# Six matmuls of a blank tile on TensorE ahead of the first projection of a two-block perceiver kernel

## The chip, the cores and the metric

The kernel runs on one NeuronCore of one Trainium2 chip. The metric is device time in microseconds (us) of one launch; lower is better. The engines are TensorE (PE in the profile; its weight loads have a row of their own, PEld), VectorE (DVE), ScalarE (ACT), GpSimd (POOL) and SyncE (SP), which here only issues DMAs.

## The reference, cut to what matters

`x` is (2, 64, 256), `ctx_1024` is (2, 1024, 256), all float32. Six residual steps follow one another, each on a layer norm of `x`:

```python
x = x + L0_xattn(ctx_1024, layernorm(x))   # 16 query heads, 4 key/value heads of 64, RMS norm of q and k
x = x + L0_attn(layernorm(x))              # scan along the sequence, then a feed-forward of 512
x = x + L0_ffn(layernorm(x))               # 8 experts of 128, best two
x = x + L1_xattn(layernorm(x), ctx_1024, ctx_1024)   # 16 heads of 16
x = x + L1_attn(layernorm(x))              # one head of 256, own activation before the softmax
x = x + L1_ffn(layernorm(x))               # shared expert and 16 experts of 128, best two
```

The first work of all, and the only part that the change touches, is the projection of the context inside the first step:

```python
k = (inputs @ wk.T).reshape(B, S_kv, HK, D)      # inputs = ctx_1024
v = (inputs @ wv.T).reshape(B, S_kv, HK, D)
k = rmsnorm(k, k_norm_w)
```

## The kernel before, in words

Each engine has a program of its own, written out by hand in order; semaphores tie them together. Nothing reorders them.

**Loads.** SP issues them in one queue (line 270): `x`, the joint key and value weight `wkv0`, the context's first chunk in two halves, the constants, then chunk 1, `wq0`, chunks 2 and 3, and the rest. A chunk is 512 of the 2,048 context rows, stored with features on the partitions.

**The first projection.** Context and weight are each split into a high part (a copy rounded to fp32r, by ACT, lines 857 to 861 and 815) and a low part (the difference to the float32 value, by DVE at line 1000, for some pieces by POOL at line 335). `kv_mm(i)` (line 362, its matmuls at line 385) makes the keys and values of 128 context rows: high by high, high by low, low by high, two matmuls of 512 columns each, into bank i mod 4 of PSUM. There are 16 such tiles. `kv_mm(i)` for i of 4 or more waits until tile i - 4 has been read out (semaphores `kn0` and `v0`). ACT squares the keys (line 778) and copies the values (line 780), DVE sums the squares (line 1007), POOL raises the sums to the power -0.5 (line 327), DVE scales the keys (line 1016, semaphore `kn0`), and TensorE turns them (`k_turn`, line 436).

**TensorE's order at the start** is `kv_mm(0)` without its low part, the transposition of the first layer norm (`turn`, line 446), the low part of `kv_mm(0)`, `kv_mm(1)` to `kv_mm(3)`, the query projection from `wq0` (`linear`, line 588, eight matmul rows), then `kv_mm(4)` to `kv_mm(15)` with `k_turn` and the query's transpositions (`q_turn`, line 456) between them, and then the attention (lines 475 and 515). POOL has between its powers the low parts of chunk 3 (line 335) and four powers for the query's norm (line 346). DVE begins with the layer norm of `x` (line 969), which waits for the load of `x`.

**The helper** `keep_warm(n, src)` (line 579) issues n matmuls of 128x128 by 128x256 float32 from `src` into bank 0, whose result nobody reads. The kernel before has one call of it, at line 742, in the last attention, with n = 5 and the tile `oT`. The profile shows two rows for each float32 matmul.

**The tile `decays`** (128x256 float32) is written by DVE late in the first block (lines 1145 and 1147) and read by the scan after that. Before that point nothing reads or writes it.

Of the kernel before, what the change touches and what calls it, by code (L numbers as in the profile page):

```python
# [78 lines left out]
def build(nc, t):  # L79

    with ExitStack() as ctx:
        known = {}

        def sem(name):

            if name not in known:
                known[name] = nc.alloc_semaphore(name=name)
            return known[name]
# [13 lines left out]
        def new(name, shape, dt=F32):  # L102
            return place(name, shape, dt, region(4 * int(np.prod(shape[1:]))))
# [71 lines left out]
        decays = new("decays", [P, KT, B, T])  # L175
# [20 lines left out]
        def kv_bank(i):  # L196

            return banks[i % 4]
# [49 lines left out]
        def s_(name, n=1):  # L248

            if name not in small:  # L250
                small[name] = (sum(k for _, k in small.values()), n)
                assert sum(k for _, k in small.values()) <= 400
            at, n = small[name]
            return sm[:, at:at + n]
# [8 lines left out]
        def loaded(eng, name):  # L263
            eng.wait_ge(sem("dma_" + name), 16)
# [96 lines left out]
        def _(pe):  # L361
            def kv_mm(i, low=None):


                c = i // 4
                if not low and (i == 2 or i % 4 == 0):
                    pe.wait_ge(sem("ctx_hi"), {0: 1, 2: 2}.get(i, c + 2))
                if i == 0 and not low:
                    pe.wait_ge(sem("wkv_split0"), 1)
                if i >= 4:  # L370
                    pe.wait_ge(sem("kn0"), i - 3)
                    pe.wait_ge(sem("v0"), i - 3)
                sl = slice(i * P, (i + 1) * P)
                parts = [(ctx_hi, wkv_hi[0]), (ctx_hi, wkv_lo[0]), (ctx_lo, wkv_hi[0])]
                for n, (a, w) in enumerate(parts):
                    if low is not None and low != (n == 2):
                        continue
                    if n == 1 and i == 0:
                        pe.wait_ge(sem("wkv_split0"), 2)
                    if n == 2 and i % 4 == 0 and c < 3:  # L380
                        pe.wait_ge(sem("ctx_lo_dve"), c + 1)
                    if n == 2 and i in (2, 12, 14):
                        pe.wait_ge(sem("ctx_lo_pool"), {2: 1, 12: 2, 14: 3}[i])
                    for k in range(KT):
                        mm = pe.matmul(kv_bank(i)[:], a[:, k, sl], w[:, k, :],  # L385
                                       start=(n == 0 and k == 0), stop=(n == 2 and k == KT - 1))
                if low is not False:
                    mm.then_inc(sem("kv_mm0"), 1)
# [51 lines left out]
            def turn(name, src, dst_ps):  # L440

                pe.wait_ge(sem("turn_in"), nth(TURNS, name))
                if name == "lnA":
                    loaded(pe, "consts")
                for k in range(KT):
                    mm = pe.transpose(dst_ps[:, k * P:(k + 1) * P], src[:, k * P:(k + 1) * P], ident)
                mm.then_inc(sem("turned"), 1)
# [131 lines left out]
            def keep_warm(n, src):  # L579


                for _ in range(n):
                    pe.matmul(banks[0][:, 0:D], src[:, 0:P], src, start=True, stop=True)

            def linear(out, lhs, rhs, n):

                for k in range(n):
                    mm = pe.matmul(out, lhs(k), rhs(k), start=(k == 0), stop=(k == n - 1))  # L588
                return mm

            kv_mm(0, False)
            turn("lnA", zn, bank_a)
            kv_mm(0, True)
# [5 lines left out]
            for n in range(2):  # L599
                mm = linear(W1_[:, n * 512:(n + 1) * 512], lambda k: zT[:, k, :],  # L600
                            lambda k: wq0[:, k, n * 512:(n + 1) * 512], KT)
# [35 lines left out]
            for j in range(FF // P):  # L637
                mm = linear((bank_b, bank_c)[j // 2][:, (j % 2) * P:(j % 2 + 1) * P],
                            lambda k: fc[:, k, j * P:(j + 1) * P], lambda k: zT[:, k, :], KT)
                if j % 2 == 1:  # L640
                    mm.then_inc(sem("ff_h"), 1)
            loaded(pe, "proj")
            for k in range(FF // P):
                if k % 2 == 0:
# [9 lines left out]
            pe.wait_ge(sem("kept"), nth(KEPT, "lnC"))  # L654
            loaded(pe, "rw0")
            linear(bank_b[:, 0:E0], lambda k: zT[:, k, :], lambda k: rw0[:, k, :],
                   KT).then_inc(sem("router_mm"), 1)
            loaded(pe, "w1")
# [299 lines left out]
        def _(dve):  # L958
# [8 lines left out]
            def layer_norm(name, src, meanwhile=None):  # L967

                link(dve.bn_stats(s_("bn", 6), src))
                link(dve.bn_aggr(s_(name + "_mv", 2), s_("bn", 6)))  # L970
                dve.tensor_scalar(s_(name + "_ve"), s_(name + "_mv", 2)[:, 1:2], LN_EPS, None,  # L971
                                  ALU.add).then_inc(sem("var"), 1)
                if meanwhile is not None:
                    meanwhile()
                dve.wait_ge(sem("root"), nth(ROOTS, name))
                ins = dve.tensor_scalar(zn[:], src, s_(name + "_mv", 2)[:, 0:1], s_(name + "_rs"),
                                        ALU.subtract, ALU.mult)
                if name == "lnB":
                    link(ins)
                else:  # L980
                    then(dve, ins, "turn_in", nth(TURNS, name))
# [124 lines left out]
                low(ctx_lo[:, :, sl], ctx_raw[:, c, :, 0:n], ctx_hi[:, :, sl], "ctx_lo_dve")  # L1106


            loaded(dve, "x")
            layer_norm("lnA", xs[:])  # L1110
            dve.wait_ge(sem("wkv_split0"), 1)
# [257 lines left out]
```

## Time and profile before

| | us |
|---|---|
| median of 3 runs | 216.13 |
| lowest and highest | 215.3 and 216.4 |
| the profiled execution, its own time | 215.41 |
| its span, first to last instruction | 213.5 |
| PE busy | 191.2 (90%) |
| DVE busy | 133.0 (62%) |
| ACT busy | 111.2 (52%) |
| POOL busy | 31.5 (15%) |

The span leaves 1.9 us of the execution's own time around it. A row of the timeline gives the start of a piece of work in us from the start of the span, its length, its engine, its line and what it makes from what; in square brackets stands how long the engine had been idle before, and who released it. Matmul rows overlap one another, so the pace of TensorE is read from start to start.

### The profile page before, as it was taken

What the parts mean: (1) busy time and instruction counts of PE and PEld (TensorE: products, weight loads), DVE (VectorE), ACT (ScalarE), POOL (GpSimd) and SP (SyncE); (2) the same over time, 40 slices, a digit from 0 to 9 for tenths busy, and PEclk for the clock granted to TensorE, in tenths of its full rate; (3) what the DMA queues carried; (4) which work ended last, traced back from release to release, by engine and by line L of the source; (5) the groups of instructions that cost most, each with busy time, mean ns of one, the idle gap of its engine ahead of it and who ended that gap; (6) DMA issues with size and microseconds to landing.
All of it is one profiled execution on the core that took longest, in us unless ns stands there. A gap on an engine that the chain in (4) does not pass through costs nothing.

```text
span 213.5 us, 4419 instructions
## 1 busy us (share of the span) xinstructions
PE 191.2 (90%) x1738; PEld 141.0 (66%) x1738; DVE 133.0 (62%) x290; ACT 111.2 (52%) x227; POOL 31.5 (15%) x39
## 2 busy tenths in 40 slices
PE   0799999979999999999999998999997875889993
PEld 0576888544555556789897894465665753679991
DVE  2563685579676764155346636988996353577774
ACT  2654676789676763044264377888886213022220
POOL 1239995620000000021010100000000010100000
PEclk9999999999999999999999999999999999999999
DMA  6998000000000000490000001993006500000000
GB/s 183 393 416 326 0 0 6 0 0 3 0 3 0 3 0 3 160 426 6 0 0 3 3 0 28 427 425 158 3 3 196 225 0 0 3 2 0 0 3 25
DMA packets 4035, 18.32 MB, mean 86 GB/s; under 512 B 808, under 2 KB 1712, under 8 KB 2992
## 3 DMA queue, kind: packets, MB, share of 16 engines
q1 hardware_dynamic: 4016, 18.05, 21.9%
q8 instruction: 14, 0.23, 0.4%
q14 instruction: 5, 0.04, 0.1%
HBM read 17.91 MB, written 0.13 MB: 85 GB/s over the span
## 4 chain that ended last, share of the span: by engine, by line
PE 74%; DVE 10%; issue 7%; ACT 5%; DMA 2%; POOLq 0%; POOL 0%; SPq 0%; DVEq 0%
PE bank L385 12%; PE bank L515 7%; PE wide L475 7%; PE bank L588 6%; PE bank L550 6%; PE wide L494 6%; PE bank L403 5%; PE bank L420 5%; PE wide L588 4%; DVE nmx L1024 3%; PE bank L765 3%; PE bank L557 3%; ACT prob L822 2%; DMA wkv_raw<-in_wkv 2%; DVE pt L1051 2%
## 5 line engine op out<-in xcount | busy, mean ns | idle before, releaser
L1024 DVE TENSOR_REDUCE nmx<-wide 128x1 f32<-128x1024 f32 x32 | 39.1, 1223 | 13.5 <-PE wide L475 7.9
L822 ACT ACTIVATE prob<-wide,nmx 128x1024 f32<-128x1024 f32 x32 | 35.7, 1114 | 5.4 <-DVE nmx L1024 4.8
L515 PEld LDWEIGHTS bank<-consts,prob 64*128 64x128 f32 x512 | 20.3, 138 | 22.4 <-issue 20.7
L832 ACT ACTIVATE pt<-bank 128x512 f32<-128x512 f32 x32 | 19.1, 598 | 13.1 <-PE bank L515 12.9
L515 PE MATMUL bank<-consts,prob 64*128 64x64 f32 x512 | 22.0, 225 | 3.5 <-DVE pt L1051 2.6
L319 POOL TENSOR_TENSOR sm<-sm,half 128x1 f32<-128x1 f32 x8 | 4.4, 553 | 138.9 <-DVE sm L971 133.5
L1051 DVE COPY pt<-bank 128x512 f32<-128x512 f32 x32 | 21.8, 683 | 3.8 <-PE bank L515 3.7
L475 PE MATMUL wide<-kT,qT 64*128 64x512 f32 x64 | 18.1, 641 | 1.4 <-ACT prob L822 0.8
L588 PEld LDWEIGHTS bank<-zT,wgu 128*128 128x128 f32 x136 | 17.5, 192 | 2.1 <-issue 1.4
L588 PE MATMUL bank<-zT,wgu 128*128 128x128 f32 x136 | 18.0, 276 | 0.8 <-DVE hid L1273 0.8
L494 PE MATMUL wide<-kT,qT 64*128 64x512 f32 x64 | 17.8, 636 | 0.2 <-ACT prob L822 0.2
L385 PE MATMUL bank<-wkv_hi,ctx_hi 128*128 128x512 f32 x32 | 12.0, 458 | 6.7 <-ACT ctx_hi L861 6.7
L327 POOL TENSOR_TENSOR krs<-kss,half 128x4 f32<-128x4 f32 x16 | 16.1, 1009 | 9.3 <-DVE kss L1007 9.3
L550 PE MATMUL bank<-pt,vals 128*64 128x256 f32 x128 | 16.5, 386 | 0.0
L953 ACT ACTIVATE hid<-bank 128x128 f32<-128x128 f32 x17 | 4.7, 278 | 17.7 <-PE bank L588 17.7
L1007 DVE TENSOR_REDUCE kss<-ksq 128x4 f32<-128x260 f32 x16 | 6.7, 421 | 10.8 <-ACT ksq L778 10.6
L793 ACT ACTIVATE kT<-bank,cols 128x512 f32<-128x512 f32 x8 | 5.5, 688 | 12.5 <-PE bank L403 12.5
L802 ACT ACTIVATE vals<-bank 128x256 f32<-128x256 f32 x16 | 6.1, 384 | 11.1 <-PE bank L420 11.1
L385 PEld LDWEIGHTS bank<-wkv_hi,ctx_hi 128*128 128x128 f32 x32 | 5.9, 206 | 7.8 <-ACT ctx_hi L861 6.7
L385 PE MATMUL bank<-wkv_lo,ctx_hi 128*128 128x512 f32 x32 | 10.9, 424 | 0.0
L778 ACT ACTIVATE ksq<-bank 128x256 f32<-128x256 f32 x16 | 6.2, 384 | 9.0 <-PE bank L385 8.9
L765 PE MATMUL bank<-wdn,hid 128*128 128x256 f32 x34 | 10.1, 384 | 0.7 <-DVE acc L1286 0.7
(192 smaller groups left out, 336.2 us busy)
## 6 DMA issues: line engine op xcount, KB each, us to landing
wgu<-in_wgu SPq DMA_DIRECT2D x1, 2304.0 KB, 15.9
wdn<-in_wdn SPq DMA_DIRECT2D x1, 2176.0 KB, 8.7
w<-in_w SPq DMA_DIRECT2D x2, 1024.0 KB, 7.5
wgu<-in_wgu SPq DMA_DIRECT2D x1, 2048.0 KB, 10.8
ctx_raw<-in_ctxT SPq DMA_DIRECT2D x3, 512.0 KB, 8.1
wq<-in_wq SPq DMA_DIRECT2D x1, 1024.0 KB, 7.3
wo<-in_wo SPq DMA_DIRECT2D x1, 1024.0 KB, 12.2
watt<-in_watt SPq DMA_DIRECT2D x1, 1024.0 KB, 4.8
```

The source lines that it names most:

```text
L327: pool.tensor_tensor(krs[:, i % 2], kss[:, i % 2], half[:, 0:4], ALU.pow).then_inc(sem("krs"), 1)
L385: mm = pe.matmul(kv_bank(i)[:], a[:, k, sl], w[:, k, :], start=(n == 0 and k == 0), stop=(n == 2 and k == KT - 1))
L475: mm = pe.matmul(scores(0, i)[:, c * 512:(c + 1) * 512], qT0[at:at + 64, b, 2 * r:2 * r + 2, :], kT0[at:at + 64, pair, b * S + c * 512:b * ...
L494: mm = pe.matmul(scores(1, i)[:, c * 512:(c + 1) * 512], qT1[at:at + 64, b, KT * c + ft, 2 * (j % 2):2 * (j % 2) + 2], kT1[at:at + 64, ft, ...
L515: mm = pe.transpose(tr_ps[x][:, kt * T:(kt + 1) * T], prob[at, i % 3, kt * P:(kt + 1) * P], ident[at, at])
L550: mm = pe.matmul(pv_ps[g % 2][64 * j:64 * j + 64, 0:256], v[:, (2 * hf + j) * D0:(2 * hf + j + 1) * D0], pt[:, (2 * g + j) % 4, kt, :], st ...
L588: mm = pe.matmul(out, lhs(k), rhs(k), start=(k == 0), stop=(k == n - 1))
L765: pe.matmul(banks[2 + m % 2][:, 0:D], hid[:, m % 2, 1, :], wdn[:, m, :], start=True, stop=True).then_inc(sem("exp_dn"), 1)
L822: act.activation(prob[:, i % 3], scores(l, i)[:], ACT.Exp, bias=nmx[:, l, i:i + 1], accum_out=sums[:, l, i:i + 1]).then_inc(sem(f"exp{l}"), 1)
L832: act.activation(pt_half(i, 0), tr_ps[0][:].rearrange("p (k q) -> p k q", k=NKEY), ACT.Copy).then_inc(sem(f"pt_even{l}"), 1)
L1024: dve.tensor_reduce(nmx[:, l, i:i + 1], scores(l, i)[:], AX.X, ALU.max, negate=True).then_inc(sem(f"nmx{l}"), 1)
L1051: dve.tensor_copy(pt_half(i, 1), tr_ps[1][:].rearrange("p (k q) -> p k q", k=NKEY)).then_inc(sem(f"pt_odd{l}"), 1)
```

## The change

DVE sets the tile `decays` to zero as its first instruction and raises a new semaphore, `blank`. TensorE waits for that semaphore and then runs `keep_warm` with n = 6 on this tile, ahead of `kv_mm(0)`. `decays_flat` is the tile as 128x256. Bank 0, into which the six matmuls write, is the bank of `kv_mm(0)`, whose first matmul overwrites it (`start`).

```diff
+            decays_flat = decays[:].rearrange("p k b t -> p (k b t)")
+
             def linear(out, lhs, rhs, n):
...
+            pe.wait_ge(sem("blank"), 1)
+            keep_warm(6, decays_flat)
             kv_mm(0, False)
             turn("lnA", zn, bank_a)
             kv_mm(0, True)
...
+            dve.memset(decays[:].rearrange("p k b t -> p (k b t)"), 0.0).then_inc(sem("blank"), 1)
             loaded(dve, "x")
             layer_norm("lnA", xs[:])
             dve.wait_ge(sem("wkv_split0"), 1)
```

TensorE's order at the head of its program before (line 385 is `kv_mm`, line 446 the transposition of the first layer norm; in brackets the semaphores that an instruction waits for):

```order
L360 UNCONDITIONAL_BRANCH [waits barrier_Pool_Activation_PE_DVE_SP_release]
L385 MATMUL bank<-wkv_hi_51,ctx_hi 128x512 [waits wkv_split0,ctx_hi]
L385 MATMUL bank<-wkv_hi_51,ctx_hi 128x512
L385 MATMUL bank<-wkv_lo_53,ctx_hi 128x512 [waits wkv_split0]
L385 MATMUL bank<-wkv_lo_53,ctx_hi 128x512
L446 MATMUL wide<-consts,zn 128x128 [waits dma_consts,turn_in]
```

and the same place in the changed kernel:

```order
L360 UNCONDITIONAL_BRANCH [waits barrier_Pool_Activation_PE_DVE_SP_release]
L583 MATMUL bank<-decays 128x256 [waits blank]
L583 MATMUL bank<-decays 128x256 x5
L385 MATMUL bank<-wkv_hi_51,ctx_hi 128x512 [waits wkv_split0,ctx_hi]
L385 MATMUL bank<-wkv_hi_51,ctx_hi 128x512
L385 MATMUL bank<-wkv_lo_53,ctx_hi 128x512 [waits wkv_split0]
```

Six float32 matmuls stand ahead of the first projection, behind a wait for `blank` alone; what follows them keeps its order and its waits.

DVE's head in the changed kernel (line numbers are 4 or 5 higher there than before; `BN_STATS` to the first `TENSOR_SCALAR` are the layer norm of `x`):

```order
L961 UNCONDITIONAL_BRANCH [waits barrier_Pool_Activation_PE_DVE_SP_release]
L1113 MEMSET decays 128x256
L973 BN_STATS sm<-xs 128x6 [waits dma_x]
L974 BN_AGGR sm<-sm 128x2 [waits dve_link]
L975 TENSOR_SCALAR sm<-sm 128x1 [waits dve_link]
```

The memset stands ahead of the wait for the load of `x` and waits for nothing but the start of the program; the rest of DVE's order is as before.

## Rows read from the trace of the kernel before

**Rows 1.** The profile page: the granted clock of TensorE in 40 slices.

```profile
PEclk9999999999999999999999999999999999999999
```

**Rows 2.** The chain that ended last, in order of time, 1 to 40 us: start, length, work.

```profile
1.18 3.84 DMA wkv_raw<-in_wkv
5.04 1.06 ACT wkv_hi L857
6.09 0.53 ACT ctx_hi L861
6.66 2.08 PE bank L385 x4
8.74 0.43 PE wide L446 x2
9.16 5.86 PE bank L385 x20
15.02 3.43 PE wide L588 x8
...
20.27 2.77 PE bank L385 x12
...
39.05 0.38 ACT ksq L778
```

**Rows 3.** The timeline of PE, 6 to 15 us.

```profile
6.66 1.22 PE L385 MATMUL bank<-wkv_hi,ctx_hi 128*128 128x512 f32 x2 [6.66 <-ACT ctx_hi L861]
7.68 1.05 PE L385 MATMUL bank<-wkv_lo,ctx_hi 128*128 128x512 f32 x2
...
10.67 1.05 PE L385 MATMUL bank<-wkv_lo,ctx_hi 128*128 128x512 f32 x2
11.52 0.76 PE L385 MATMUL bank<-wkv_hi,ctx_lo 128*128 128x512 f32 x2
12.12 0.62 PE L385 MATMUL bank<-wkv_hi,ctx_hi 128*128 128x512 f32 x2
12.58 0.63 PE L385 MATMUL bank<-wkv_lo,ctx_hi 128*128 128x512 f32 x2
...
14.86 0.59 PE L588 MATMUL wide<-wq,zT 128*128 128x512 f32 x1
```

**Rows 4.** The timeline of all engines, 0 to 9 us: what starts early, and two low parts.

```profile
0.73 0.11 POOL L312 MEMSET ksq<- 128x8 f32 x1 [0.29 <-POOLq L1360]
...
2.86 0.43 DVE L969 BATCH_NORM_STATS2 sm<-xs 128x6 f32<-128x256 f32 x1 [2.86 <-DMA xs<-in_x]
...
6.20 1.23 DVE L1000 TENSOR_TENSOR wkv_lo<-wkv_raw,wkv_hi 128x1024 fp32r<-128x1024 f32 x1 [1.35 <-ACT wkv_hi L857]
...
7.34 0.68 DVE L1000 TENSOR_TENSOR ctx_lo<-ctx_raw,ctx_hi 128x512 fp32r<-128x512 f32 x1
```

**Rows 5.** Lines 1145 and 583: minimum, median, maximum in ns, first and last start.

```profile
L1145 DVE COPY decays<-sm x1: 283/283/283, 87.6 to 87.6; 128x256 f32<-128x256 f32 x1
...
L583 PE MATMUL bank<-oT x10: 379/379/379, 181.4 to 183.4; 128*128 128x256 f32 x10
```

**Rows 6.** The timeline of PE, 177 to 184.5 us, around the call of the helper before.

```profile
177.31 0.68 PE L588 MATMUL wide<-wide 128*128 128x128 f32 x4
180.19 0.33 PE L736 MATMUL wide<-consts,att 128*128 128x128 f32 x1 [2.20 <-ACT att L944]
180.90 0.70 PE L739 MATMUL wide<-att_v_sb,att 128*128 128x256 f32 x2 [0.38 <-DVE att L1251]
181.44 2.32 PE L583 MATMUL bank<-oT 128*128 128x256 f32 x10
```

**Rows 7.** DMA issues: KB each, us from issue to landing (for several, the median).

```profile
ctx_raw<-in_ctxT SPq DMA_DIRECT2D x3, 512.0 KB, 8.1
wq<-in_wq SPq DMA_DIRECT2D x1, 1024.0 KB, 7.3
```

**Rows 8.** The timeline of SP, two of its issues.

```profile
4.07 0.43 SPq L270 DMA_DIRECT2D wq<-in_wq  x1
4.54 1.16 SPq L270 DMA_DIRECT2D ctx_raw<-in_ctxT  x2
```

**Rows 9.** The timeline of POOL, 15 to 32 us: powers, with low parts between.

```profile
15.93 1.99 POOL L327 TENSOR_TENSOR krs<-kss,half 128x4 f32<-128x4 f32 x2 [1.68 <-DVE kss L1007]
17.88 2.53 POOL L335 TENSOR_TENSOR ctx_lo<-ctx_raw,ctx_hi 128x512 fp32r<-128x512 f32 x2
20.79 1.01 POOL L327 TENSOR_TENSOR krs<-kss,half 128x4 f32<-128x4 f32 x1 [0.38 <-DVE kss L1007]
```

**Rows 10.** The timeline of ACT, DVE and PE: chunk 2's high part, two scaled keys, two starts.

```profile
12.86 1.06 ACT L815 ACTIVATE ctx_hi<-ctx_raw 128x1024 fp32r<-128x1024 f32 x1
...
29.82 0.42 DVE L1016 TENSOR_TENSOR kn<-bank,krs 128x256 f32<-128x256 f32 x1 [0.27 <-POOL krs L327]
...
31.12 0.62 PE L385 MATMUL bank<-wkv_hi,ctx_hi 128*128 128x512 f32 x2
```

## The prediction, as put on record before any run of the changed kernel

> **What bounds the kernel now.** I read the granted clock first. The page shows TensorE at its full level, 2.4 GHz, in every slice from the first on [rows 1]. So I checked it against the pace of one kind of work that does not change: the fp32r matmuls of 512 columns of the first projection [rows 3]. From 10.67 to 11.52 two of them took 0.85 us, 0.43 each, which is 512 columns at 1.2 GHz. From 12.12 to 12.58 two took 0.46 us, 0.23 each, the pace of 2.4 GHz with a little on top. The pace changed at about 11.8. Where page and rows differ I go by the rows: until then TensorE was on its lower level. Ahead of that it had done nothing for 6.66 us, and then worked for 5.1 us.
>
> Second, the chain that ended last [rows 2]. A load of weights, two ACT copies, and from 6.66 on TensorE without a break: 4 matmuls, the two transpositions, 20 matmuls, the query projection, and so on to 39.05. So in the first 40 us TensorE sets the end, and the slow stretch lies on that path. Third, what else runs beside it: POOL's powers and low parts [rows 9], which come close to setting the pace after 16 us.
>
> **The change part by part.** *The memset.* DVE's first work starts at 2.86 because it waits for `x`; POOL, released by the same start of the program, works at 0.73 [rows 4]. A copy of the same tile took 0.28 us [rows 5], so the memset is over by 0.73 + 0.28 = 1.0 at the latest, 1.8 us before DVE has anything else to do. Cost: nothing.
>
> *The six matmuls.* The existing call shows two rows for each, ten starts from 181.4 to 183.4, so 2.0 / 9 = 0.22 us a row at the full level [rows 5]. Twelve rows take 2.7 us at that level and 5.3 us at half of it. With the first row at about 1.3 (the memset's end and 0.25 us more, as from the end of DVE's low part of the weight, 6.20 + 1.23 = 7.43, to the matmul at 7.68 that waited for it [rows 3, 4]), they end between 4.0 and 6.6. The first projection cannot start before 6.66, when ACT's high part of the context is there [rows 3]. So they lie wholly inside idle time. If they ended somewhat late, the first pair would move by that, but the next pair waits for that low part and starts at 7.68 whatever the clock; there are 0.5 us in hand.
>
> *The clock.* Before, 5.1 us lay between the start of TensorE's work and the change of pace. The same 5.1 us from 1.3 is 6.4, just ahead of the first projection. It need not be the same in every run: the three runs go from 215.3 to 216.4, and the profiled one, 215.41, is 0.7 below the median of 216.13. If all of that came from a later change of pace, at half a us lost for each us later, the rise would come up to 2 us later, at 8.4, and 0.35 us (half of 7.68 to 8.4) of the following gain would be lost.
>
> *What the faster start is worth on TensorE.* From the second pair at 7.68 to the query projection at 14.86 lie 7.18 us [rows 3]. In it are 22 matmuls of 512 columns and two transpositions. At the full level twelve such matmuls take 2.77 us [rows 2], 0.231 each: 22 x 0.231 = 5.08, and the transpositions half of 0.43, 0.22: 5.30. TensorE gains 7.18 - 5.30 = 1.88 us, and the query projection starts at 12.98. Its weight, issued at 4.07, lands 7.3 us later, at 11.4 [rows 7, 8], so it is there. The first pair gains nothing, for the reason above.
>
> The Trainium skill gives a rule for this sum ("TensorE: Matmul & The Clock Gate", "HAM oscillation"): the loss is the throttled time times one less the ratio of the clocks. By it the 5.1 us would be worth 2.6 us, and the time 212.8. The rows give less, since part of the slow stretch waits for DVE anyway. The same page (Part 1) names the two clock levels and says that activity releases the lower one.
>
> *What is late next.* Not all of the 1.88 can be kept, as POOL does not move with TensorE. Tile 12 of the projection needs the scaled keys of tile 8, done at 29.82 + 0.42 = 30.24, and started at 31.12: 0.88 us in hand [rows 10]. Those keys hang on POOL, which from 15.93 on has work without a break but for 0.38 us before 20.79 [rows 9]. That row of work starts when DVE has done chunk 2's low part, and that follows ACT's high part at 12.86 [rows 10]. ACT could take it up as soon as the chunk is there: issued at 4.54, with 8.1 us to land (the middle one of the three), so 12.64 [rows 7, 8]: 0.22 us earlier, no more. POOL therefore can be earlier by 0.22 + 0.38 = 0.60, and tile 12 by 0.60 + 0.88 = 1.48. I take **1.5 us** as the gain. The ends: 0.9 if POOL does not move at all, 1.9 if it never holds TensorE up. I take the middle value, because its three terms are rows. A rise of the clock at 8.4 still leaves 1.5 on TensorE, so the cap hides it.
>
> After tile 12 TensorE is the slower of the two again, and what follows to 213.5 starts from its results or from ACT's and DVE's answers to them; the late weights are issued on TensorE's progress. So the gain is kept to the end.
>
> **The sum.** Profiled execution 215.41, less 1.5: **213.9 us**. It stands against a median of 216.13, so the median should fall by 2.2: the changed kernel no longer depends on when exactly the clock rises, as long as it does so by about 8, and the runs of before that lost more by it gain more.
>
> **Rivals.** *A: a blank tile does not count.* All operands are zero, and whatever releases the clock may look at what the array does. Then TensorE changes pace where it did before, and the time is 215.4 to 216.1, no change. For it: no row here shows a matmul of zeros; the existing call uses `oT`, which holds data. Against: the clock cannot be seen to depend on data in any row either. The Trainium skill ("TensorE: Matmul & The Clock Gate", Part 1) says of another limiter, one of the peak current, that all-zero operands do not trip it. No run here shows that, and if the release of the clock worked likewise, it would be this rival's time.
>
> *B: the clock falls back in the pause.* If it rises early, say at 5, the blanks end soon after, and TensorE idles to 6.66 and again from 7.1 to 7.68; the lower level might return, and the kernel would lose most of the gain: 215 to 216, no change. Against it: from 178.0 to 180.19 TensorE idled for 2.20 us, did one transposition, idled for 0.38, and the helper's rows after that still went at 0.22 [rows 5, 6]. That pause is longer.
>
> *C: slower, by an overrun.* TensorE works in order, so the first projection cannot start before the last blank. If the blanks begin late and stay at the lower level all the time without raising it, they end at their start plus 5.3, and the second pair is pushed beyond 7.68 as soon as the blanks begin after about 1.9. If the memset ran only beside the layer norm, at 2.9, they would end at 8.4, and the second pair would start at 8.9 instead of 7.68: 1.2 us more, 216.6 from the profiled run's 215.4. Against the late start speaks POOL at 0.73 [rows 4]. It also needs the rivals' missing release, as with the clock raised the overrun pays itself back.
>
> **How the numbers follow.** A measurement of this kernel can tell about 0.5% from no change, 1.1 us, so faster means under 215.05. The forecast with its bounds (gain 0.9 to 1.9, and half a us of scatter) has 0.77 and lies at 213.1 to 214.8. A has 0.12, B 0.06, C 0.05. Faster is the forecast, 0.77; same is A and B, 0.18; slower is C, 0.05. The range, 213.1 to 215.4, leaves out C, half of B and A above its lowest value, about 2 in 10.
>
> **What would show it.** In the profile after, twelve rows of line 583 from about 1.3, ending before 6.7; the clock risen by the first projection, so that pairs of line 385 follow one another at 0.46 and not 0.85 between 7.7 and 11.5; the query projection at 13.0 and not 14.86; chunk 2's high part on ACT after a wait for its load; tile 12 waiting for DVE's key scaling; the first 39 us shorter by 1.5. The prediction is wrong if the pairs still take 0.85 after 8.5 (A or B; blanks that speed up midway tell B from A), if the second pair starts after 7.8 (C), or if the shift of 13.0 does not arrive at 39.

## The result, and the profile after

The changed kernel takes 215.36 us, the median of 22 runs (213.78 to 216.58), against 216.09 for 22 runs of the kernel before. The ratio is 0.9966, with a 95% interval of 0.995 to 0.9982: faster by 0.3% or 0.7 us, less than the 0.5% that the prediction called faster, and a third of the 2.2 us that it gave between the medians. A second set of 12 runs gave 216.0 against 215.76, ratio 0.9988 (0.9961 to 1.0016): no difference that can be told, as the ratio (it is not simply that of the two medians) and the medians point opposite ways.

The profiled execution took 214.25 us, its span 212.3. Its timeline of PE at the start (start, length, work; in brackets the idle time before and who ended it):

```profile
1.19 2.93 PE L583 MATMUL bank<-decays 128*128 128x256 f32 x6 [1.19 <-DVE decays L1113]
3.91 1.55 PE L583 MATMUL bank<-decays 128*128 128x256 f32 x6
...
7.11 0.73 PE L385 MATMUL bank<-wkv_hi,ctx_hi 128*128 128x512 f32 x2 [1.65 <-ACT ctx_hi L865]
...
7.92 0.73 PE L385 MATMUL bank<-wkv_lo,ctx_hi 128*128 128x512 f32 x2
...
10.56 0.63 PE L385 MATMUL bank<-wkv_hi,ctx_hi 128*128 128x512 f32 x2
11.03 0.61 PE L385 MATMUL bank<-wkv_lo,ctx_hi 128*128 128x512 f32 x2
...
13.30 3.59 PE L590 MATMUL wide<-wq,zT 128*128 128x512 f32 x8
```

Against [rows 3]: the first six rows of the blanks run from 1.19 to the next start at 3.91, 2.72 us, and the next six take 1.55, so the pace doubled during the blanks, at about 4. A pair of the projection goes at 0.47 (10.56 to 11.03) where it went at 0.85. The query projection starts at 13.30 instead of 14.86. The chain that ended last, in order of time:

```profile
1.18 4.28 DMA wkv_raw<-in_wkv
5.48 1.06 ACT wkv_hi L861
...
13.46 3.43 PE wide L590 x8
...
37.90 0.38 ACT ksq L782
```

Against [rows 2]: the weight landed 0.44 us later than in the profile of before (4.28 against 3.84), and the end of the projection is 1.15 us earlier, 37.90 against 39.05. What the prediction called late next is there too, from the timelines of ACT, POOL, DVE and PE:

```profile
12.99 1.06 ACT L819 ACTIVATE ctx_hi<-ctx_raw 128x1024 fp32r<-128x1024 f32 x1 [1.57 <-DMA ctx_raw<-in_ctxT]
...
20.52 1.01 POOL L327 TENSOR_TENSOR krs<-kss,half 128x4 f32<-128x4 f32 x1
...
29.36 0.43 DVE L1020 TENSOR_TENSOR kn<-bank,krs 128x256 f32<-128x256 f32 x1 [0.60 <-POOL krs L327]
...
29.89 0.70 PE L385 MATMUL bank<-wkv_hi,ctx_hi 128*128 128x512 f32 x2
```

ACT waits 1.57 us for chunk 2; POOL's gap of 0.38 before that power is gone [rows 9]; tile 12 starts at 29.89, 0.1 behind the keys that it needs (29.79), where it had 0.88 in hand [rows 10].

So in this execution the start went as forecast in kind; the end of the projection gained 1.15 us where 1.5 was forecast. What the runs have beside it shows in the mean granted clock of each. The profile prints the full level for all that lies ahead of the first rise [rows 1], so a mean below 0.995 means that the clock fell again after its rise (the short stretch behind TensorE's last work counts up to 0.004). All runs of both kernels that list it:

| mean clock | kernel before: runs, median | changed kernel: runs, median |
|---|---|---|
| 0.995 and more | 43, 215.86 us | 7, 214.34 us |
| 0.988 to 0.992 | 49, 215.86 us | 21, 215.74 us |
| 0.98 to 0.984 | none | 6, 216.33 us |

Where the clock stays up, the changed kernel's median is 1.5 us below that of the kernel before. In 27 of its 34 runs it falls, and there, by the medians, the gain is gone. So far this is only a difference between groups of runs; the experiments look for its cause.

### The profile page after: what moved, and what is told of

Same layout as the page of the kernel before. It is cut to its first block, busy times and chain, and to the rows that moved or that the text cites. A ratio compares the mean times of both kernels' runs of the same rounds, so it can differ in the third digit from the quotient of the medians.

```text
span 212.3 us, 4444 instructions
## 1 busy us (share of the span) xinstructions
PE 193.8 (91%) x1750; PEld 142.3 (67%) x1750; DVE 132.8 (63%) x291; ACT 110.9 (52%) x227; POOL 31.5 (15%) x39
## 4 chain that ended last, share of the span: by engine, by line
PE 74%; DVE 10%; issue 7%; ACT 5%; DMA 2%; POOLq 0%; POOL 0%; SPq 0%; DVEq 0%
PE bank L385 10%; PE bank L515 7%; PE wide L475 7%; PE bank L590 7%; PE bank L550 6%; PE wide L494 6%; PE bank L403 5%; PE bank L420 5%; PE wide L590 4%; DVE nmx L1028 3%; PE bank L769 3%; PE bank L557 3%; ACT prob L826 2%; DMA wkv_raw<-in_wkv 2%; DVE pt L1055 2%
## 5 line engine op out<-in xcount | busy, mean ns | idle before, releaser
L385 PE MATMUL bank<-wkv_hi,ctx_hi 128*128 128x512 f32 x32 | 11.2, 430 | 1.6 <-ACT ctx_hi L865 1.6
L806 ACT ACTIVATE vals<-bank 128x256 f32<-128x256 f32 x16 | 6.1, 384 | 11.1 <-PE bank L420 11.1
L550 PEld LDWEIGHTS bank<-pt,vals 128*64 128x64 f32 x128 | 8.4, 136 | 3.2
L385 PE MATMUL bank<-wkv_lo,ctx_hi 128*128 128x512 f32 x32 | 10.1, 395 | 0.1
L1020 DVE TENSOR_TENSOR kn<-bank,krs 128x256 f32<-128x256 f32 x16 | 6.7, 420 | 5.3 <-POOL krs L327 5.3
L385 PE MATMUL bank<-wkv_hi,ctx_lo 128*128 128x512 f32 x32 | 10.0, 395 | 0.0
```

The lines of the kernel that those rows point to most:

```text
L385: mm = pe.matmul(kv_bank(i)[:], a[:, k, sl], w[:, k, :], start=(n == 0 and k == 0), stop=(n == 2 and k == KT - 1))
L550: mm = pe.matmul(pv_ps[g % 2][64 * j:64 * j + 64, 0:256], v[:, (2 * hf + j) * D0:(2 * hf + j + 1) * D0], pt[:, (2 * g + j) % 4, kt, :], st ...
```

## The experiments

**Where does the clock fall?** First the two kernels as they are, again.

> The kernel before, unchanged, for the mean granted clock of its runs. Theory P (the clock falls again in the pause between the blanks and the first projection, in part of the changed kernel's runs): here the clock rises once, nothing precedes it, so every run has a mean clock of 0.998 to 1.000 and times of 215.3 to 217. Theory L (the low mean clocks of the changed kernel's runs come from a late stage, and its spread of 213.8 to 216.6 from the landing of the first loads): runs at 0.980 to 0.992 are as frequent here as in the changed kernel, about 3 in 4.

Measured: 215.89 us, ratio 1.0008 (0.9989 to 1.0026). Eight of 12 runs have a mean clock of 0.988 to 0.992: the kernel before falls too. Theory P, as it was put there, is wrong on this. Theory L has the falls right, but not how often: over all runs of the kernel before it is 49 of 92, not 3 in 4, and none at 0.98.

> The changed kernel, unchanged, for a second profile and more runs. Both theories: times of 213.8 to 216.6, mean clocks of 0.98 to 1.000. Theory P: where the profiled run has a mean clock of 0.992 or less, the granted clock is below 1.00 somewhere between 4 and 15 us and nowhere after 40 us, and pairs of line 385 take 0.85 us there instead of 0.46. Theory L: the granted clock falls after 40 us, or not at all.

Measured: the second set above; ten of 12 runs at 0.98 to 0.992. The profiled one took 216.35 us. Its granted clock by stretches (stretch, length, PE busy and instructions, granted clock, DMA share, GB/s):

```profile
4.50:15.00 10.50, 9.37 (x37) 1.00 1.00 386
15.00:175.00 160.00, 152.12 (x1512) 1.00 0.21 83
175.00:178.60 3.60, 1.63 (x10) 1.00 0.00 0
178.60:185.40 6.80, 6.19 (x15) 0.50 0.01 2
```

and its timeline of PE there:

```profile
175.95 0.68 PE L590 MATMUL wide<-wide 128*128 128x128 f32 x4
178.83 0.48 PE L740 MATMUL wide<-consts,att 128*128 128x128 f32 x1 [2.20 <-ACT att L948]
179.69 1.22 PE L743 MATMUL wide<-att_v_sb,att 128*128 128x256 f32 x2 [0.38 <-DVE att L1256]
180.70 4.47 PE L583 MATMUL bank<-oT 128*128 128x256 f32 x10
184.97 0.62 PE L446 MATMUL wide<-consts,zn 128*128 128x128 f32 x2
```

The clock is up all through the start and falls at 178.6, in the last attention: TensorE waits 2.20 us for the softmax, and from there to 185.4 the clock is at 1.2 GHz. The helper's ten rows, put there in the kernel before to bridge the next wait, take 4.47 us instead of 2.32 [rows 6], and the last layer norm's transposition queues behind them. In the changed kernel's first profile the clock held there:

```profile
176.14 0.68 PE L590 MATMUL wide<-wide 128*128 128x128 f32 x4
179.01 0.33 PE L740 MATMUL wide<-consts,att 128*128 128x128 f32 x1 [2.19 <-ACT att L948]
...
180.26 2.32 PE L583 MATMUL bank<-oT 128*128 128x256 f32 x10
183.06 0.44 PE L446 MATMUL wide<-consts,zn 128*128 128x128 f32 x2 [0.47 <-DVE zn L980]
```

From the scores (the row of four ahead of the wait) to that transposition the fall makes it 184.97 - 175.95 = 9.02 us, against 183.06 - 176.14 = 6.92 with the clock held: 2.1 us. In the profile of the kernel before of this batch the same piece took 7.73 us (a shorter fall, 0.8 us); in the first profile of before 6.92. The Trainium skill ("TensorE: Matmul & The Clock Gate", "HAM oscillation") says that a wait between bursts of matmuls can bring the lower level back. These traces agree, with 2.20 us of waiting ahead of a granted clock of 0.50; but the same wait also passes without a fall, as [rows 6] show.

**How many blanks?** Nine, and in a second kernel four:

```diff
-            keep_warm(6, decays_flat)
+            keep_warm(9, decays_flat)
```

> Nine blanks in place of six. Three more matmuls are six rows, 1.3 us at the full level: with a rise at 4 they end at 6.5 to 6.8, just ahead of the first projection at 6.7 to 7.1, with a rise at 7.5 at about 8.2, 0.5 us into the second pair's place. Theory P: the pause is gone, so the mean clock is 0.998 or more in nearly all runs and the median falls from 215.4 to 213.9 to 214.6. Theory L: the mean clocks are spread as with six (about 3 in 4 runs at 0.992 or less), and the median stays at 215.4, or is up to 0.5 above it by the overrun.

Measured: 215.08 us, ratio 0.9977 (0.9951 to 1.0002); nine of 12 runs below 0.995. The profile has no idle time ahead of the projection, whose query part starts at 12.99, and the late clock falls in it all the same. The share of low clocks is that of six blanks, as theory L has it; the median is 0.3 us below what that theory gave, less than the interval tells apart.

> Four blanks in place of six: eight rows, which end between 3.0 and 4.6, so the pause before the first projection is 0.4 to 0.9 us longer than with six (2 to 4 us in all). Theory P: more runs fall back or never rise ahead of the projection, median 215.6 to 216.4. Theory L: only the rise counts, which blanks of 1.7 to 3.4 us bring about or not; mean clocks as with six, median within 0.3 us of 215.4.

Measured: 216.07 us, ratio 1.0012 (0.999 to 1.0033). Here theory P's mechanism can be seen. The granted clock of the profiled run:

```profile
0.00:5.20 5.20, 3.78 (x8) 1.00 0.55 166
5.30:8.70 3.40, 1.40 (x7) 1.00 1.02 351
8.80:12.00 3.20, 3.20 (x9) 0.50 1.00 415
12.20:15.00 2.80, 2.80 (x13) 1.00 1.03 409
```

TensorE idled for 2.33 us between the blanks and the projection, and the clock fell from 8.8 to 12.0, just under the projection. So a pause ahead of the projection can cost the gain; with four blanks it did in the one profile. In the five profiles with six blanks it did not.

**The late pause covered.** Four more helper matmuls fill the 2.2 us in which TensorE waits for the softmax:

```diff
+            keep_warm(4, oT_flat)
             pe.wait_ge(sem("att_exp"), 1)
             pe.transpose(bank_c[:, 0:P], att_e, ident).then_inc(sem("att_e_turn"), 1)
```

> The kernel before with four helper matmuls of oT into bank 0 behind the scores of the last attention, in the 2.2 us in which TensorE waits for the softmax: eight rows, 1.7 us at the full level, so they cost nothing there. Theory L (the clock falls in this late pause in part of the runs of both kernels, which takes 1.0 to 2.3 us and hides what the start gains): nearly all runs at a mean clock of 0.997 or more, and the median falls from 215.8 to 215.0 to 215.5. Theory P (falls early only): mean clocks and median as for the kernel before, 215.8.

> The changed kernel (six blanks at the start) with the same four helper matmuls in the late pause. Theory L alone: nearly all runs at 0.997 or more, median 213.8 to 214.3, 1.2 to 1.6 below the kernel before with the same cover: the gain that was forecast, once the late fall is out of the way. Theory L with P (an early fall as well in part of the runs): runs remain at about 0.992 and 0.7 to 1.5 us longer, and the median is 214.3 to 215.2. Neither: as the changed kernel, 215.4 to 216.0, mean clocks spread from 0.98 to 1.

> Nine blanks at the start and the four helper matmuls in the late pause. Theory L alone: as with six and the cover, or up to 0.3 us longer by the overrun of the blanks. Theory L with P: the pause ahead of the first projection is filled, so runs at 0.992 go, and the median is 213.9 to 214.3, 0.3 to 0.9 below six blanks with the cover. Neither: 215.1 as nine blanks without the cover.

| kernel, with the cover | median us | ratio to the kernel before | runs below 0.995 |
|---|---|---|---|
| without blanks (f0) | 215.37 | 0.9981 (0.996 to 1.0002) | 0 of 12 |
| six blanks (f1) | 214.34 | 0.9918 (0.9896 to 0.994) | 0 of 6 |
| nine blanks (f2) | 214.59 | 0.9921 (0.9898 to 0.9944) | 0 of 8 |

The falls are gone from all three, so the pause is what brings them on. The kernel before gains 0.6 us by the cover, with an interval that just reaches no change; the changed one gains 0.5 or 0.7% (0.9918 against 0.9966 or 0.9988), 1.0 or 1.5 us. The blanks are now worth 1.03 us, 215.37 - 214.34.

The profiles show what a fall costs up to the end. From the scores of the last attention to the end of the span it is 36.1 to 36.2 us in the nine profiles whose clock held there, with the cover and without it, so the cover brings nothing but the clock, and costs nothing. It is 37.1 to 37.2 in three with a short fall (the kernel before of the second set, nine blanks, and g3 below) and 38.45 in the changed kernel's with the long one.

Nine blanks look no better than six, but both profiles of nine with the cover (f2, and g2 below) have a pause that no other profile has, between two halves of one set of matmuls. Here f2:

```profile
144.63 0.42 PE L557 MATMUL bank<-pt,vals 128*32 128x128 f32 x7 [0.86 <-issue]
```

TensorE waited there for nothing that the profile shows. The stretch from the end of the first projection's keys to the scores takes 139.2 us in these two and 138.2 in the other eleven. The cause of that pause, and how many runs have it, stay open, so the medians of nine and of six do not compare the blanks alone.

In the profiles of f1 and f2 something else also held TensorE up at the start. Here f1 (timeline of all engines):

```profile
7.88 1.35 POOL L335 TENSOR_TENSOR ctx_lo<-ctx_raw,ctx_hi 128x512 fp32r<-128x512 f32 x1 [3.40 <-ACT ctx_hi L866]
...
8.01 1.77 DVE L1005 TENSOR_TENSOR ctx_lo<-ctx_raw,ctx_hi 128x512 fp32r<-128x512 f32 x1
...
9.83 0.50 PE L385 MATMUL bank<-wkv_hi,ctx_lo 128*128 128x512 f32 x1 [0.74 <-DVE ctx_lo L1005]
```

DVE's half of the low part took 1.77 us instead of 0.68 [rows 4], since POOL had begun its own half 0.13 us earlier; TensorE waited for it, and the query projection started at 14.52. The weight had landed late, ACT taking it up at 5.70 instead of 5.04, so DVE came to its half after POOL. The Trainium skill ("SBUF — State Buffer", "Who interferes with whom") says that a VectorE instruction with two SBUF inputs contends with a GpSimd one that reads SBUF, that what they share is an exclusive lock, and that the order of issue decides who waits. The rows agree: 8.01 and 1.77 give 9.78, which is 0.55 after POOL's end at 9.23, a little less than DVE's usual length.

**POOL held back** until DVE has done its half:

```diff
                 pool.wait_ge(sem("ctx_hi"), 2 if c == 0 else c + 2)
+                if c == 0:
+                    pool.wait_ge(sem("ctx_lo_dve"), 1)
```

> The kernel before with the late cover, and with POOL's low part of chunk 0 held back until DVE has done its own half. In the profiles of both covered kernels with blanks, POOL came first (7.88 us) because the weight had landed late, and DVE's half took 1.77 us instead of 0.68, with TensorE waiting 0.74 us for it. Theory C (this clash of DVE and POOL, decided by when the weight lands, is the second thing that eats the gain): the long runs of the covered kernel (215.9 to 216.7, 5 of 12) get rarer, median 214.8 to 215.2, DVE's half 0.68 us. Theory D (the long runs come from the late landing itself): median 215.4 as without the hold, with the same long runs.

> Six blanks, late cover, and the hold of POOL. Theory C: no run above 214.7, median 213.6 to 214.1, 1.2 to 1.5 below the same kernel without blanks: the forecast gain, with both losses out of the way. Theory D: median 214.3 as without the hold, 1.0 below its partner without blanks.

> Nine blanks, late cover, and the hold. Theory C: the long runs of nine blanks with the cover (215.75 and 216.06) go, median 213.7 to 214.2. If a fall of the clock between the blanks and the projection still costs six blanks anything, nine are 0.2 to 0.5 shorter than six; if not, they are equal or up to 0.2 longer by the overrun. Theory D: median 214.6 as without the hold.

> The changed kernel with the hold alone, without the late cover. Theory L (the late fall is the larger of the two losses): mean clocks of 0.98 to 0.992 in about 3 of 4 runs, as for the changed kernel, and a median of 214.8 to 215.6. Theory C as the larger: median below 214.6, spread below 1.5.

| kernel, with the hold | median us | ratio to the kernel before | runs below 0.995 |
|---|---|---|---|
| no blanks, cover (g0) | 215.06 | 0.9956 (0.9931 to 0.9981) | 0 of 12 |
| six blanks, cover (g1) | 214.09 | 0.9911 (0.988 to 0.9943) | 1 of 8 |
| nine blanks, cover (g2) | 214.33 | 0.9927 (0.99 to 0.9955) | 0 of 9 |
| six blanks, no cover (g3) | 215.55 | 0.9981 (0.9955 to 1.0007) | 11 of 12 |

The weight of g3's profile was later still than f1's, taken up at 5.83, and with the hold DVE came first all the same:

```profile
8.14 0.69 DVE L1006 TENSOR_TENSOR ctx_lo<-ctx_raw,ctx_hi 128x512 fp32r<-128x512 f32 x1
...
8.97 1.30 POOL L337 TENSOR_TENSOR ctx_lo<-ctx_raw,ctx_hi 128x512 fp32r<-128x512 f32 x1 [4.52 <-DVE ctx_lo L1006]
```

Its query projection started 13.61 - 5.83 = 7.78 us after the weight was taken up, f1's 14.52 - 5.70 = 8.82: without the hold the clash cost 1.04 us there. In the profile of g1 the weight was taken up at 5.25, POOL begins at 8.38, DVE's half takes 0.68, the query projection starts at 13.03, and the late stage keeps its clock:

```profile
175.00:178.60 3.60, 3.16 (x16) 1.00 0.00 0
178.60:185.40 6.80, 5.34 (x30) 1.00 0.01 2
```

By the ratios to the kernel before, the hold brings 0.5 us without blanks, 0.15 with six, and costs 0.1 with nine, all less than the intervals tell apart, and runs of up to 216.3 remain without blanks; theory C is shown as a mechanism in the rows, and its price over many runs is not settled. In g3 the hold without the cover leaves the time where it was: the late fall is the larger loss. The cover is all that separates g1 from g3, run side by side: 215.55 - 214.09 = 1.46 us, with intervals that lie apart. The blanks are worth 0.97 us here, 215.06 - 214.09. The best version is the changed kernel with the cover, with or without the hold: 0.8 to 0.9% under the kernel before, and under the changed kernel by more than its interval.

## Why the prediction was wrong

**The memset and the six matmuls: right.** The memset lies at 0.86 to 1.13, the first blank starts at 1.19 (1.3 was expected), the blanks end at 5.46, and the projection does not wait for them.

**The clock: right in kind, and rivals A and B fail.** Blanks of zeros do raise it, ahead of the projection in all five profiles with six of them. The 5.1 us carried over from the kernel before gave 6.4; the rise came at about 4 in the first profile and behind the blanks in f1, so that distance differs from run to run. In four of the five profiles the blanks speed up midway (their twelve rows take 4.27 to 4.96 us in all); in f1 they go at the lower level to the end, 5.49 us, and the first pair of the projection at the full one. A fall in the pause before the projection (B) showed with four blanks, not with six. C did not occur.

**The gain on TensorE: mis-sized, by one execution.** From the second pair to the query projection the sum gave 5.30 us, and it measured 13.30 - 7.92 = 5.38; the query projection came at 13.30 instead of 12.98 with a weight that landed 0.44 late. But the profile of before had the latest change of pace of four profiles of that start. The others (those of e0, f0 and g0) changed at about 11.1, 10.5 and 10.2 instead of 11.8, and began the query projection at 14.62, 14.47 and 14.18 instead of 14.86. Their mean with it is 14.53. Six blanks give 13.22 on the mean of four profiles, and 14.52 in the fifth, f1, where DVE and POOL clash. The 1.88 us is 1.3 on the mean of the four, and 1.05 with f1 counted in, before POOL takes its part. This also answers the term that made 1.5 into 2.2 for the median: it took the 0.7 between the first profiled run and the median for later rises in the other runs, and among the profiles that run had the latest rise. By the prediction's own half a us for each us, 0.7 is a rise 1.4 later and not 2.

**What is late next: right in kind, smaller in size.** Tile 12 waited for the keys, as worked out. It came 31.12 - 29.89 = 1.23 us earlier, not 1.48, as its keys moved by 0.45 and not 0.60. At the end of the projection (the last squaring of keys) the first pair of profiles is 1.15 apart. Over the profiles, it comes at 38.72 on the mean of four without blanks and at 37.73 on that of four with six and no clash: 1.0 us, which is also what the blanks are worth by the medians once the late pause is covered, 1.03 and 0.97. The clash of DVE's and POOL's low parts, about 1.0 us in f1, was not in the prediction. The rows of both stood in its trace, side by side, at 7.34 and 7.74, with DVE ahead.

**The gain kept to the end: this step failed.** "What follows to 213.5 starts from its results" holds up to the last attention, 138.2 us later, and there it fails: the order of the work stays, but not its clock. A wait of 2.2 us lets the clock fall in part of the runs, of either kernel, and it does so in 27 of 34 runs of the changed kernel against 49 of 92. I had read that very wait as evidence that the clock holds, from one execution in which it held [rows 6]. Up to the end a fall costs about 1.0 us in three profiles and 2.3 in a fourth. If the runs at 0.988 to 0.992 lose 1.0 and those at 0.98 to 0.984 lose 2.3, the changed kernel loses 1.0 us in the mean and the kernel before 0.5, which leaves 0.5 of the gain of 1.0: an estimate, beside 0.7 in the first set of runs and none in the second. With the wait covered, the changed kernel is at 214.34, beside the forecast of 213.9.

That the median of 215.36 lies inside the stated range, 0.04 under its end, is luck: that end was not set by a loss of this kind.

**What stays open.** Why the changed kernel meets the late fall more often, and longer, than the kernel before. All kernels whose clock rises in the blanks do so (nine blanks 9 of 12, g3 11 of 12). In the four profiles without blanks, a later rise at the start goes with later scores in the last attention (rises at 10.2, 10.5, 11.1 and 11.8, scores at 176.53, 176.89, 177.03 and 177.31), which ties the late wait to the rise; with blanks this tie may be cut. That it decides about the fall is an argument, not a measurement. It is also open why the kernel before shows the same median, 215.86, with and without a fall, though a fall costs 1.0 us in its one profile that has it.

## What to carry to other kernels

A gain at the start of a kernel arrives at its end only if the stages behind it keep their pace in every run, so look at the mean clock of many runs, not at one profile, before counting on a wait that seemed harmless. Raising TensorE's clock with idle matmuls ahead of the first real one works, but a later wait may need a cover of its own, as the one of 2.2 us did here, and the two together gave more than either: 0.8% against 0.1 to 0.3% for the blanks and 0.2% for the cover. Where two engines share work whose order is left to the landing of a load, read what each order costs: in f1 the wrong one took back about as much as the blanks had brought.

## What the runs showed of the hardware

Matmuls of zeros raise the granted clock as others do: six rows of line 583 took 2.72 us from start to start before the rise, and the next six 1.55. The profile's clock row prints the full level ahead of the first rise, in all profiles, while equal matmuls go at the pace of 1.2 GHz there (a pair of line 385 in 0.85 us and not 0.46); the pace is what to read. A DVE subtraction with two SBUF inputs took 1.77 us instead of 0.68 because a POOL one had started 0.13 us before it. And the same wait of 2.2 us was followed by a fall of the clock in some executions of one kernel and by none in others: a granted clock of 0.50 from 178.6 to 185.4 in one profile of the changed kernel, 1.00 in the other.
